# Layer 0's entry: statistics among the mixture's last sums, the first norm taken straight from the mixture's result, the residual written later

## The chip, the cores and the metric

One core of one Trainium2 chip runs one program. The metric is the device time of that program in microseconds (us). The engines are named as the profile names them: PE is TensorE's matmul, PEld its weight load, DVE is VectorE, ACT is ScalarE, POOL is GpSimd, SP is SyncE, which here only issues transfers.

## The reference

A token model in stages, all in float32, for a batch of 2 with 288 tokens of 192 features each: a patch tokenizer, a linear attention, a mixture of 8 experts, then 8 transformer layers, then a second mixture. The place of the change is the seam between the first mixture and the transformer layers:

```python
h = h + _L0_ffn_ref(_layernorm(h, axis=-1), ...)          # the mixture of 8 experts
h = h + _L1_attn_ref(_layernorm(h, axis=-1), ...)         # the 8 layers
# inside _L1_attn_ref:
out = x                                                   # the residual, already normed
for l in range(L):                                        # L = 8
    out = out + _msa(_layernorm(out, ln1_g[l], ln1_b[l]), ...)
    h = _layernorm(out, ln2_g[l], ln2_b[l])
    h = gelu(h @ w1[l].T + b1[l])
    out = out + (h @ w2[l].T + b2[l])
```

Two norms follow each other at that seam: the one whose result is the layers' residual, and layer 0's first.

## The kernel before

Every engine has its own instruction stream, written out by hand in the order in which it runs, and semaphores join the streams. The order of the steps is therefore the order of the code. The 576 tokens lie in six tiles of 96 tokens (TILES = 6, NT = 3 a batch element). `H` holds the running sum of the whole model, `R` the residual of the eight layers, `xn` a normed input, and `mv` and `rstd` a token's mean and variance and the reciprocal root of the latter.

**The mixture's end.** For each expert PE makes the products of `gate`, `up` and `down`. For the last expert `down` makes six tiles of sums in two banks in turn, and DVE adds each to `H` (`add`, L1093, counted by `m_added`). PE's tile i waits for the add of tile i-2.

**The entry to the layers.** DVE takes the statistics of all six tiles of `H` (`norm_stats`, L159 and L164). POOL adds eps and takes the power -1/2 (`norm_rstd`, L170 and L172). DVE writes `R` from `H` (`norm_apply`, L179). Then layer 0's own norm of batch element 0 takes the statistics of `R` (`norm`, L1704 and L1708), POOL makes its `rstd` (L1678, L1680), and DVE writes `xn` (`apply`, L1714).

**Layer 0's projection.** PE turns `xn` (`turn`, L1473), DVE scales it out of the bank to `pT` (L1722), ACT and DVE split `pT` and the weights into a high and a low part (`input_parts` L1620 and L1733, `weight_parts` L1615 and L1727), and PE makes queries and keys (`query`, L1486). ACT and DVE split those (`split`, L1625 and L1740), SP copies them to `qk_stack` (`stack`, L1414), and PE makes the values (`values`, L1497), which DVE takes to `v_ext` (L1746). Then 18 units of a row pass follow (`row`): PE makes scores (L1509) and DVE takes their maxima (`minus_max`, L1753). After them come nine steps of exponentials (`exps`, `scores` L1536, `weigh` L1550).

**The filler.** PE has no work during the two norms, so `idle_products(0, 35)` (L320) gives it 35 products into a bank that nobody reads. The trace records each of them as two instructions.

`begin` holds the entry and layer 0's first half. The loop `body` follows seven times.

Of the kernel before, what the change touches and what calls it, by code (L numbers as in the profile page):

```python
# [19 lines left out]
ALU = mybir.AluOpType  # L20
# [3 lines left out]
B = 2  # L24
D = 192
CH = (128, 64)
TILE = 96
NT = 3
TILES = B * NT
# [17 lines left out]
E1, F1, F1C = 8, 384, 3  # L47

LAYERS, MLP, MLPC = 8, 768, 6
EPS_LN, EPS_RMS = 1e-5, 1e-6  # L50
# [27 lines left out]
def build(nc, a, out):  # L78
# [5 lines left out]
    def sem(name):  # L84
        return ctx.enter_context(nc.semaphore(name))

    with ctx:
# [9 lines left out]
        minus_half = sb("minus_half", [128, TILES])  # L97
        eps5 = sb("eps5", [128, TILES])
        carrier = sb("carrier", [1, 1])
        table_carrier = sb("table_carrier", [1, 1])  # L100
        cols = sb("cols", [128, C_N])
        H = sb("H", [TILE, TILES, D])
        xn = sb("xn", [TILE, TILES, D])
# [27 lines left out]
        def normed_base(norm):  # L131
            return T_NORMS * T_N + (norm - NORM_A) * TILES
# [23 lines left out]
        def norm_stats(dve, step, src, rows, norm):  # L156

            for i in range(TILES):
                last = nc.vector.bn_stats(stats[0:rows[i % NT], i, :], src(i))  # L159
            step(last)  # L160
            nc.vector.memset(carrier[:, :], 0.0)
            for i in range(TILES):
                r = rows[i % NT]
                last = nc.vector.bn_aggr(mv[0:r, i, :], stats[0:r, i, :])  # L164
            last.then_inc(var_ready, 1)

        def norm_rstd(pool, norm, eps, n_step):

            pool.wait_ge(var_ready, norm + 1)
            nc.gpsimd.tensor_tensor(veps[:, :], mv[:, :, 1], eps[:, :], ALU.add).then_inc(pool_step, 1)  # L170
            pool.wait_ge(pool_step, n_step + 1)
            nc.gpsimd.tensor_tensor(rstd[:, :], veps[:, :], minus_half[:, :], ALU.pow).then_inc(rstd_ready, 1)  # L172

        def norm_apply(dve, src, dst, rows, norm):

            dve.wait_ge(rstd_ready, norm + 1)
            for i in range(TILES):
                r = rows[i % NT]
                nc.vector.tensor_scalar(dst(i), src(i), mv[0:r, i, 0:1], rstd[0:r, i:i + 1],  # L179
                                        ALU.subtract, ALU.mult).then_inc(normed, 1)  # L180
# [136 lines left out]
        def idle_products(to, n):  # L317

            for k in range(n):
                nc.tensor.matmul(bank[:, to, 0:128], ident[:, :], ones[:, :], start=True, stop=True)  # L320
# [533 lines left out]

        MIDS = [(m, slice(0, B)) for m in range(F1C - 1)] + [(F1C - 1, slice(b, b + 1)) for b in range(B)]

        def of_expert(t, e):
# [202 lines left out]
        def mix_vector(dve):  # L1062
# [28 lines left out]
            def add(e, i):  # L1091
                dve.wait_ge(down_done, e * TILES + i + 1)
                nc.vector.scalar_tensor_tensor(H[:, i, :], bank[0:TILE, 6 + i % 2, 0:D], m_prob[:, e, i:i + 1], H[:, i, :],  # L1093
                                               ALU.mult, ALU.add).then_inc(m_added, 1)
# [47 lines left out]
            for e in range(1, E1):  # L1142
# [13 lines left out]
                mid(e, 3)  # L1156
                low(e, 2)
                low(e, 3)
            for i in range(TILES):
                add(E1 - 1, i)  # L1160
            dve.wait_ge(m_added, E1 * TILES)

# [2 lines left out]

        def pair(name):  # L1170
            return [sem(f"{name}{b}") for b in range(B)]

        l_qkv_in = sem("l_qkv_in")
        l_pvec_in = sem("l_pvec_in")
        l_mvec_in = sem("l_mvec_in")
        w1_in = sem("w1_in")
        w2_in = sem("w2_in")
        layer_link = sem("layer_link")
        l_var = pair("l_var")
        l_eps = pair("l_eps")  # L1180
        l_rstd = pair("l_rstd")
        l_normed = pair("l_normed")
        l_turned = pair("l_turned")
# [43 lines left out]
        class Steps:  # L1227


            def norm(self, b, n, second): pass  # L1230
            def apply(self, b, n, second): pass
            def turn(self, b, n, second): pass
# [21 lines left out]
            def first_weights(self, k): pass  # L1254
            def load_project(self, n): pass
            def load_mlp(self, n): pass

        def project(s, b, n):

            s.norm(b, n, 0)  # L1260
            s.apply(b, n, 0)
            if b == 0:
                s.weight_parts(n)
            s.turn(b, n, 0)
            s.input_parts(b, n)
            for u in range(QK_UNITS):
                s.query(b, n, u)
                s.split(b, n, u)
            for c in range(2):
                s.stack(b, n, c)  # L1270
            for j in range(NT):
                s.values(b, n, j)

        def mlp(s, b, n, closing=False):

# [83 lines left out]
                    s.collect(b, n, k // NT)  # L1359

        def begin(s):
            project(s, 0, 0)
            half(s, 0, 0, None, 0)

        def body(s, n):
# [100 lines left out]
        def layers_tensor(pe):  # L1466
# [124 lines left out]
                    turn_last(pe, b, (SIDE, SIDE + 1))  # L1591

            s = Tensor()
            idle_products(0, 35)
            pe.wait_ge(presets, PRESETS)
            begin(s)
            with pe.Fori(0, LAYERS - 1) as n:
# [73 lines left out]

        def layers_pool(pool):
            class Pool(Steps):
                def norm(self, b, n, second):
                    t = slice(b * NT, (b + 1) * NT)
                    k = 2 * n + second + 1
                    pool.wait_ge(l_var[b], k)
                    nc.gpsimd.tensor_tensor(veps[:, t], mv[:, t, 1], eps5[:, t], ALU.add).then_inc(l_eps[b], 1)  # L1678
                    pool.wait_ge(l_eps[b], k)
                    nc.gpsimd.tensor_tensor(rstd[:, t], veps[:, t], minus_half[:, t], ALU.pow).then_inc(l_rstd[b], 1)  # L1680

                def turn(self, b, n, second):
                    if second:
                        pool.wait_ge(l_mvec_in, n * 32 + 32)
                        pool.wait_ge(l_normed[b], 2 * NT * n + 2 * NT)
                        t = R[:, b * NT:(b + 1) * NT, :]
                        nc.gpsimd.tensor_tensor(t, t, m_row[:, :].unsqueeze(1).to_broadcast([TILE, NT, D]),
                                                ALU.add).then_inc(r_biased[b], 1)

                def close_norm(self, b):  # L1690
                    last_rstd(pool, b)

            norm_rstd(pool, NORM_R, eps5, NORM_R)
            s = Pool()
            begin(s)
            with pool.Fori(0, LAYERS - 1) as n:
                body(s, n)
            end(s)

        def layers_vector(dve):  # L1700
            class Vector(Steps):
                def norm(self, b, n, second):
                    for i in range(b * NT, (b + 1) * NT):
                        last = nc.vector.bn_stats(stats[0:TILE, i, :], R[:, i, :])  # L1704
                    self.step(last)
                    nc.vector.memset(carrier[:, :], 0.0)
                    for i in range(b * NT, (b + 1) * NT):
                        last = nc.vector.bn_aggr(mv[0:TILE, i, :], stats[0:TILE, i, :])  # L1708
                    last.then_inc(l_var[b], 1)
# [108 lines left out]
            def step(ins):  # L1818
                linked(dve, ins)
            s = Vector()  # L1820
            s.step = step
            nc.vector.tensor_copy(ident_r[:, :], ident[0:TILE, 0:TILE])
            norm_stats(dve, step, lambda i: H[:, i, :], full, NORM_R)
            norm_apply(dve, lambda i: H[:, i, :], lambda i: R[:, i, :], full, NORM_R)
            dve.wait_ge(normed, normed_base(NORM_R + 1))
            begin(s)
            with dve.Fori(0, LAYERS - 1) as n:
                s.step, counted = loop_linker(dve, layer_link, n * LINKS)
# [749 lines left out]
```

## Time and profile before

| | us |
|---|---|
| three runs, median | 1131.12 |
| three runs, lowest and highest | 1123.57, 1131.49 |
| profiled execution, own time | 1134.68 |
| profiled execution, span from first to last instruction | 1132.9 |
| PE busy, share of the span | 1038.0, 92% |
| DVE busy, share of the span | 722.1, 64% |
| mean granted clock of TensorE | 0.969 of full speed |

The rows below come from the profiled execution. Its time is 1.8 us longer than its span, and 3.6 us above the median. The seam between mixture and layers lies at 269 to 293 us of the span. A start is counted in us from the start of the span. In a timeline a row merges like instructions that follow each other, and the bracket tells how long the engine was idle ahead of it and which engine, tile and line ended that.

### The profile page before, as it was taken

The numbers are of one execution on the slowest core, as the hardware profiler recorded it, in microseconds if no ns is written. First come the engines' busy times: TensorE is split into PE (matmuls) and PEld (weight loads), VectorE is DVE, ScalarE is ACT, GpSimd is POOL, SyncE is SP. The second block draws the span as 40 slices with busy tenths as digits, with TensorE's granted clock in tenths as the row PEclk, the third lists the DMA queues.
The fourth block names the chain that finished last, engine by engine and source line by source line (L and its number), as shares of the span: only waits on it lengthen the run. The fifth ranks groups of instructions, "written<-read, shape, count | busy, mean of one in ns | idle before, by whom it ended". The sixth has DMA issues, their size and how long they took to land.

```text
span 1132.9 us, 19854 instructions
## 1 busy us (share of the span) xinstructions
PE 1038.0 (92%) x7215; PEld 812.9 (72%) x7215; DVE 722.1 (64%) x1749; ACT 544.8 (48%) x960; POOL 82.2 (7%) x136
## 2 busy tenths in 40 slices
PE   6988999999799999999999999999999998899998
PEld 3767579998456756766766766766666765799997
DVE  0876468676756666666665666666666665387775
ACT  0453564441255355356356356455445545575552
POOL 1001010000000010010100100100100000100000
PEclk9999969999599999999999999999999999999999
DMA  9300012321121031031031031031031030323200
GB/s 343 93 1 1 1 39 78 94 61 50 48 59 43 7 102 42 6 102 47 0 102 47 0 102 47 0 102 47 0 102 47 0 92 1 113 78 99 63 8 16
DMA packets 36943, 64.77 MB, mean 57 GB/s; under 512 B 7224, under 2 KB 22880, under 8 KB 36128
## 3 DMA queue, kind: packets, MB, share of 16 engines
q1 hardware_dynamic: 36896, 64.13, 20.0%
q8 instruction: 31, 0.51, 0.2%
q14 instruction: 16, 0.13, 0.0%
HBM read 41.78 MB, written 0.44 MB: 37 GB/s over the span
## 4 chain that ended last, share of the span: by engine, by line
PE 75%; DVE 12%; ACT 6%; issue 5%; DMA 1%; POOL 0%; ACTq 0%; SPq 0%; DVEq 0%
PE bank L704 11%; PE bank L900 10%; PE bank L1585 9%; PE bank L1536 8%; PE bank L1550 6%; PE bank L1509 5%; PE bank L968 3%; PE bank L2094 3%; ACT probs L1637 3%; PE bank L1486 2%; PE bank L1473 2%; DVE minus_max L1753 2%; PE bank L1557 2%; PE bank L328 1%; PE bank L2095 1%
## 5 line engine op out<-in xcount | busy, mean ns | idle before, releaser
L1753 DVE TENSOR_REDUCE minus_max<-bank 96x2 fp32r<-96x576 f32 x288 | 211.6, 749 | 73.7 <-PE bank L1509 71.7
L1637 ACT ACTIVATE probs<-bank 96x576 f32<-96x576 f32 x288 | 170.4, 642 | 58.9 <-PE bank L1536 54.6
L1509 PE MATMUL bank<-qk_stack 127*96 127x288 f32 x576 | 163.2, 370 | 10.3 <-DVE minus_max L1753 8.0
L1536 PE MATMUL bank<-qk_stack 128*96 128x288 f32 x576 | 121.5, 323 | 24.8 <-ACT probs L1637 23.5
L1536 PEld LDWEIGHTS bank<-qk_stack 128*96 128x96 f32 x576 | 74.7, 164 | 85.4 <-ACT probs L1637 77.2
L1509 PEld LDWEIGHTS bank<-qk_stack 127*96 127x96 f32 x576 | 86.2, 169 | 48.4 <-DVE minus_max L1753 27.3
L704 PE MATMUL bank<-xT,w 128*128 128x288 f32 x384 | 114.0, 423 | 6.8 <-ACT xT L1610 6.8
L1585 PE MATMUL bank<-w,hidT 128*96 128x192 f32 x576 | 110.1, 328 | 0.7 <-ACT hidT L1644 0.7
L1550 PE MATMUL bank<-probs,v_ext 128*32 128x288 f32 x1152 | 100.6, 421 | 2.3 <-ACT probs L1637 0.4
L1585 PEld LDWEIGHTS bank<-w,hidT 128*96 128x96 f32 x576 | 89.2, 163 | 4.0 <-issue 2.8
L1644 ACT ACTIVATE hidT<-bank,m_cols 128x288 f32<-128x288 f32 x96 | 48.1, 502 | 84.4 <-PE bank L704 84.4
L704 PEld LDWEIGHTS bank<-xT,w 128*128 128x128 f32 x384 | 69.8, 196 | 22.7 <-issue 6.8
L1610 ACT ACTIVATE xT<-bank,m_cols 128x288 f32<-128x288 f32 (+1 forms) x32 | 17.1, 584 | 99.2 <-PE bank L1473 99.2
L900 PE MATMUL bank<-xA_parts,gate_up_parts 128*128 128x288 f32 x288 | 56.9, 308 | 2.7 <-DVE gate_up_parts L1073 1.5
L1630 ACT ACTIVATE shift_rows<-bank 6x288 fp32r<-6x288 f32 x32 | 12.5, 392 | 88.7 <-PE bank L1520 88.7
L2207 ACT ACTIVATE mid<-bank,b_cols 128x576 f32<-128x576 f32 (+1 forms) x49 | 31.9, 666 | 40.2 <-PE bank L900 40.0
L2269 DVE TENSOR_TENSOR hid_low<-mid,hid_high 128x576 fp32r<-128x576 f32 (+1 forms) x61 | 37.0, 628 | 21.7 <-ACT hid_high L2187 21.3
L1678 POOL TENSOR_TENSOR veps<-mv,eps 128x3 f32<-128x3 f32 x32 | 6.3, 196 | 592.0 <-DVE mv L1708 592.0
L900 PEld LDWEIGHTS bank<-xA_parts,gate_up_parts 128*128 128x128 f32 x288 | 45.9, 198 | 3.1 <-issue 1.6
L1740 DVE SCALAR_TENSOR_TENSOR qk_parts<-bank,p_cols,qk_parts 96x288 fp32r<-96x288 f32 x64 | 30.2, 509 | 27.4 <-ACT qk_parts L1625 27.4
L1550 PEld LDWEIGHTS bank<-probs,v_ext 128*32 128x32 f32 x1152 | 22.7, 108 | 31.0 <-ACT probs L1637 13.5
L1714 DVE TENSOR_SCALAR xn<-R,mv,rstd 96x192 f32<-96x192 f32 x96 | 30.6, 372 | 21.2 <-POOL rstd L1680 21.2
(327 smaller groups left out, 1928.1 us busy)
## 6 DMA issues: line engine op xcount, KB each, us to landing
qk_stack<-qk_parts SPq DMA_DIRECT2D x96, 216.0 KB, 3.6
w<-in_w SPq DMA_DIRECT2D x12, 576.0 KB, 5.0
w<-in_w_a SPq DMA_DIRECT2D x12, 384.0 KB, 4.3
patches<-in_patches SPq DMA_DIRECT2D x4, 1024.0 KB, 10.0
gate_up_w<-in_gate_up_a SPq DMA_DIRECT2D x8, 384.0 KB, 3.2
gate_up_w<-in_gate_up_b SPq DMA_DIRECT2D x16, 192.0 KB, 3.8
w<-in_w_b SPq DMA_DIRECT2D x16, 192.0 KB, 4.5
down_w<-in_down SPq DMA_DIRECT2D x8, 288.0 KB, 2.8
```

What stands on the lines that cost most here:

```text
L704: last = nc.tensor.matmul(out_ap, lhs(c), rhs(c), start=(c == 0), stop=(c == 1))
L900: last = nc.tensor.matmul(out_ap, w, x, start=(k == 0), stop=(k == len(passes) - 1))
L968: last = nc.tensor.matmul(bank[0:TILE, 6 + i % 2, 0:D], hid_of(e)[:, x * F1C + c, b, tokens], down_of(e)[:, w, c, :], start=(c == 0 and x ...
L1509: last = nc.tensor.matmul(bank[0:TILE, 2 * (u % 2) + r, 0:TOK], qk_stack[0:SHIFT_ROW, b, 2 * g + r, 0, j * TILE:(j + 1) * TILE], qk_stack[ ...
L1536: last = nc.tensor.matmul(bank[0:TILE, 2 * (u % 2) + r, 0:TOK], qk_stack[:, b, 2 * g + r, 1, t * TILE:(t + 1) * TILE], qk_stack[:, b, 2 * ...
L1550: last = nc.tensor.matmul(bank[32 * r:32 * r + 32, 4 + quad % 2, 0:TOK], v_ext[:, b * NT + t, 4 * quad + r, :], probs[:, (2 * k + r // 2) ...
L1585: last = nc.tensor.matmul(bank[0:TILE, SIDE + j % 2, 0:D], hidT[:, c, j * TILE:(j + 1) * TILE], w2[:, c, :], start=(c == 0), stop=(c == ML ...
L1637: nc.scalar.activation(probs[0:TILE, u % 4, :, :], bank[0:TILE, 2 * (u % 2):2 * (u % 2) + 2, 0:TOK], ACT.Exp, scale=float(DH) ** -0.5).the ...
L1644: nc.scalar.activation(hidT[:, m, :], bank[:, SIDE + m % 2, 0:TOK], ACT.Gelu, bias=m_cols[:, M_B1 + m:M_B1 + m + 1]).then_inc(gelu_ready[b ...
L1753: nc.vector.tensor_reduce(minus_max[:, j, 2 * g:2 * g + 2], bank[0:TILE, 2 * (u % 2):2 * (u % 2) + 2, 0:TOK], AX.X, ALU.max, negate=True). ...
L2094: nc.tensor.matmul(to, high, parts[:, :, c, :], start=(c == 0), stop=False)
L2269: nc.vector.tensor_tensor(hid2_low[:, m, b, :], mid2[:, m, b, :], hid2_high[:, m, b, :].bitcast(F32), ALU.subtract).then_inc(hid2_lo, 1)
```

## The change

- The mixture's last six adds are no longer one block. Batch element 0's statistics stand between them. Its mean and variance are ready while two adds are still to come, and DVE itself makes the argument of the root.
- Layer 0's first norm is no longer computed from `R`. The variance of a normed row is v/(v+eps), so norm after norm has the closed form (H - mean) * (v*(1+eps) + eps*eps)^(-1/2). DVE writes `xn` straight from `H` by it (`entry_norm`), for batch element 0.
- `R` is written later: tiles 0 to 2 after `input_parts` (`entry_residual(0)`), tiles 3 to 5 after `values` (`entry_residual(1)`). POOL's `rstd` for it is made after `xn`.
- The filler goes from 35 products to 3.
- `stack` of the first half stands right behind its two splits in the code. Only SP does anything in `stack`, so no engine's order changes by that.

```diff
-            for i in range(TILES):
-                add(E1 - 1, i)
-            dve.wait_ge(m_added, E1 * TILES)
+            def entry_stats(i):
+                dve.wait_ge(m_added, (E1 - 1) * TILES + i + 1)
+                return nc.vector.bn_stats(stats[0:TILE, i, :], H[:, i, :])
+            def entry_aggregate(b, last):
+                step(last)
+                nc.vector.memset(carrier[:, :], 0.0)
+                for i in range(b * NT, (b + 1) * NT):
+                    last = nc.vector.bn_aggr(mv[0:TILE, i, :], stats[0:TILE, i, :])
+                return last
...
+            entry_aggregate(0, entry_stats(2)).then_inc(l_var[0], 1)
+            dve.wait_ge(l_var[0], 1)
+            nc.vector.tensor_scalar(veps[:, 0:NT], mv[:, 0:NT, 1], 1.0 + EPS_LN, EPS_LN * EPS_LN, ALU.mult, ALU.add).then_inc(l_eps[0], 1)
...
         def begin(s):
-            project(s, 0, 0)
+            s.entry_norm()
+            s.weight_parts(0)
+            s.turn(0, 0, 0)
+            s.input_parts(0, 0)
+            s.entry_residual(0)
...
+            for j in range(NT):
+                s.values(0, 0, j)
+            s.entry_residual(1)
             half(s, 0, 0, None, 0)
...
-            idle_products(0, 35)
+            idle_products(0, 3)
...
 class Pool(Steps):
+                def entry_norm(self):
+                    pool.wait_ge(l_eps[0], 1)
+                    nc.gpsimd.tensor_tensor(rstd[:, 0:NT], veps[:, 0:NT], minus_half[:, 0:NT], ALU.pow).then_inc(l_rstd[0], 1)
+                    pool.wait_ge(l_normed[0], NT)
+                    norm_rstd(pool, NORM_R, eps5, NORM_R)
...
-            norm_rstd(pool, NORM_R, eps5, NORM_R)
...
 class Vector(Steps):
+                def entry_norm(self):
+                    dve.wait_ge(l_rstd[0], 1)
+                    for i in range(NT):
+                        nc.vector.tensor_scalar(xn[:, i, :], H[:, i, :], mv[0:TILE, i, 0:1], rstd[0:TILE, i:i + 1],
+                                                ALU.subtract, ALU.mult).then_inc(l_normed[0], 1)
+                def entry_residual(self, b):
+                    dve.wait_ge(rstd_ready, NORM_R + 1)
...
-            norm_stats(dve, step, lambda i: H[:, i, :], full, NORM_R)
-            norm_apply(dve, lambda i: H[:, i, :], lambda i: R[:, i, :], full, NORM_R)
-            dve.wait_ge(normed, normed_base(NORM_R + 1))
```

DVE's instructions before, from the last expert's six adds to the first row maxima:

```order
L1093 SCALAR_TENSOR_TENSOR H<-bank,m_prob,H 96x192 x6
L1822 CAST ident_r<-ident 96x96
L159 BN_STATS stats<-H 96x6 x6
L161 MEMSET carrier 1x1
L164 BN_AGGR mv<-stats 96x2 x6
L179 TENSOR_SCALAR R<-H,mv,rstd 96x192 x6
L1704 BN_STATS stats<-R 96x6 x3
L1706 MEMSET carrier 1x1
L1708 BN_AGGR mv<-stats 96x2 x3
L1714 TENSOR_SCALAR xn<-R,mv,rstd 96x192 x3
L1727 TENSOR_TENSOR qk_w_parts<-l_qkv_w,qk_w_parts 128x384
L1722 TENSOR_SCALAR pT<-bank,p_cols 96x288 x2
```

Now the same stretch begins with adds and statistics in turn, from the last expert's second add on:

```order
L1167 BN_STATS stats<-H 96x6
L1171 MEMSET carrier 1x1
L1173 BN_AGGR mv<-stats 96x2 x3
L1184 TENSOR_SCALAR veps<-mv 128x3
L1099 SCALAR_TENSOR_TENSOR H<-bank,m_prob,H 96x192 x2
L1167 BN_STATS stats<-H 96x6 x3
L1171 MEMSET carrier 1x1
L1173 BN_AGGR mv<-stats 96x2 x3
L1862 CAST ident_r<-ident 96x96
L1731 TENSOR_SCALAR xn<-H,mv,rstd 96x192 x3
L1767 TENSOR_TENSOR qk_w_parts<-l_qkv_w,qk_w_parts 128x384
L1762 TENSOR_SCALAR pT<-bank,p_cols 96x288 x2
```

The first row above is tile 2's statistics, ahead of which stand four adds with the statistics of tiles 0 and 1 between them. Of the instructions ahead of `xn`, the six writes of `R` and the three statistics of `R` are gone.

DVE's instructions now, from `pT_parts` to the maxima, where `R` is written:

```order
L1773 TENSOR_TENSOR pT_parts<-pT,pT_parts 96x288 x2
L1737 TENSOR_SCALAR R<-H,mv,rstd 96x192 x3
L1780 SCALAR_TENSOR_TENSOR qk_parts<-bank,p_cols,qk_parts 96x288 x4
L1786 TENSOR_TENSOR v_ext<-bank,p_row 96x12x16 x3
L1737 TENSOR_SCALAR R<-H,mv,rstd 96x192 x3
L1793 TENSOR_REDUCE minus_max<-bank 96x2 x18
```

Before, nothing stood at the two places of `R`.

POOL's instructions before, at the seam (`rstd` of `R`, then layer 0's own for batch element 0):

```order
L170 TENSOR_TENSOR veps<-mv,eps 128x6
L172 TENSOR_TENSOR rstd<-veps,minus_half 128x6
L1678 TENSOR_TENSOR veps<-mv,eps 128x3
L1680 TENSOR_TENSOR rstd<-veps,minus_half 128x3
```

And now:

```order
L1697 TENSOR_TENSOR rstd<-veps,minus_half 128x3
L170 TENSOR_TENSOR veps<-mv,eps 128x6
L172 TENSOR_TENSOR rstd<-veps,minus_half 128x6
```

Layer 0's power comes first, its addition of eps is gone, and the pair of six columns stands behind it.

## Rows read from the trace of the kernel before

**Rows 1.** The page's chain of work that ended last: shares by engine

```profile
PE 75%; DVE 12%; ACT 6%; issue 5%; DMA 1%; POOL 0%; ACTq 0%; SPq 0%; DVEq 0%
```

**Rows 2.** That chain in order of time, 260 to 312 us: start, length, what

```profile
273.89 1.56 DVE stats L159 x6
...
276.36 1.34 POOL rstd L172
...
281.16 0.86 POOL rstd L1680
...
282.05 0.39 DVE xn L1714
...
288.72 3.61 DMA qk_stack<-qk_parts
```

**Rows 3.** DVE's timeline: start us, length us, instruction, idle ahead

```profile
273.24 0.41 DVE L1093 SCALAR_TENSOR_TENSOR H<-bank,m_prob,H 96x192 f32<-96x192 f32 x1 [0.40 <-PE bank L968]
273.69 0.20 DVE L1822 CAST ident_r<-ident 96x96 fp32r<-96x96 f32 x1
...
277.73 1.83 DVE L179 TENSOR_SCALAR R<-H,mv,rstd 96x192 f32<-96x192 f32 x6 [1.72 <-POOL rstd L172]
279.59 0.88 DVE L1704 BATCH_NORM_STATS2 stats<-R 96x6 f32<-96x192 f32 x3
...
280.60 0.21 DVE L1708 BATCH_NORM_AGGREGATE mv<-stats 96x2 f32<-96x6 f32 x2
282.05 0.95 DVE L1714 TENSOR_SCALAR xn<-R,mv,rstd 96x192 f32<-96x192 f32 x3 [1.24 <-POOL rstd L1680]
...
284.53 0.94 DVE L1733 TENSOR_TENSOR pT_parts<-pT,pT_parts 96x288 fp32r<-96x288 f32 x2
286.64 0.52 DVE L1740 SCALAR_TENSOR_TENSOR qk_parts<-bank,p_cols,qk_parts 96x288 fp32r<-96x288 f32 x1 [1.17 <-ACT qk_parts L1625]
...
292.92 2.11 DVE L1753 TENSOR_REDUCE minus_max<-bank 96x2 fp32r<-96x576 f32 x3 [1.05 <-PE bank L1509]
```

**Rows 4.** DVE's timeline at another norm, 150 to 156 us

```profile
152.62 0.17 DVE L1098 TENSOR_SCALAR veps<-mv 128x6 f32<-128x6 f32 x1
```

**Rows 5.** PE's timeline

```profile
273.04 8.00 PE L320 MATMUL bank<-ones,ident 128*128 128x128 f32 x70
282.56 0.86 PE L1473 MATMUL bank<-ident,xn 96*96 96x96 f32 x6 [1.52 <-DVE xn L1714]
285.04 1.75 PE L1486 MATMUL bank<-pT_parts,qk_w_parts 128*96 128x288 f32 x6 [1.62 <-DVE pT_parts L1733]
...
310.43 1.33 PE L1536 MATMUL bank<-qk_stack 128*96 128x288 f32 x4 [1.41 <-ACT probs L1637]
...
312.81 1.28 PE L1536 MATMUL bank<-qk_stack 128*96 128x288 f32 x4
...
319.01 1.04 PE L1486 MATMUL bank<-pT_parts,qk_w_parts 128*96 128x288 f32 x6
...
322.71 0.77 PE L1536 MATMUL bank<-qk_stack 128*96 128x288 f32 x4
...
324.44 0.77 PE L1536 MATMUL bank<-qk_stack 128*96 128x288 f32 x4
```

**Rows 6.** Windows: length, busy PE, PEld, DVE, ACT, POOL, clock, DMA share, GB/s

```profile
284.00:286.00 2.00, 0.96 (x4) 0.96 (x5) 1.42 (x4) 0.89 (x2) 0.00 (x0) 0.54 0.00 0
...
298.00:300.00 2.00, 1.76 (x6) 0.85 (x5) 1.75 (x3) 0.00 (x0) 0.00 (x0) 0.50 0.00 0
...
314.00:316.00 2.00, 2.00 (x19) 1.17 (x18) 0.24 (x1) 0.83 (x2) 0.00 (x0) 0.78 0.04 8
```

**Rows 7.** DVE and POOL side by side, timeline near the end

```profile
982.84 0.99 DVE L2019 TENSOR_TENSOR up_parts<-w,up_parts 128x384 fp32r<-128x384 f32 x2
...
983.00 0.89 POOL L1970 TENSOR_TENSOR veps<-mv,eps 128x3 f32<-128x3 f32 x1 [16.12 <-DVE mv L1795]
```

**Rows 8.** ACT's timeline

```profile
273.29 0.52 ACT L1615 ACTIVATE qk_w_parts<-l_qkv_w 128x384 fp32r<-128x384 f32 x1 [4.81 <-PE bank L968]
```

More of the change, by code:

```diff
@@ L852, in build, with pair @@
         m_added = sem("m_added")
+        def pair(name):
+            return [sem(f"{name}{b}") for b in range(B)]
+        l_var = pair("l_var")
+        l_eps = pair("l_eps")
         MIDS = [(m, slice(0, B)) for m in range(F1C - 1)] + [(F1C - 1, slice(b, b + 1)) for b in range(B)]
@@ L1158, in mix_vector @@
                 low(e, 3)
-            for i in range(TILES):
-                add(E1 - 1, i)
-            dve.wait_ge(m_added, E1 * TILES)
-        def pair(name):
-            return [sem(f"{name}{b}") for b in range(B)]
+            def entry_stats(i):
[7 more added lines that the diff above has]
+                return last
+            add(E1 - 1, 0)
+            add(E1 - 1, 1)
+            entry_stats(0)
+            add(E1 - 1, 2)
+            entry_stats(1)
+            add(E1 - 1, 3)
+            entry_aggregate(0, entry_stats(2)).then_inc(l_var[0], 1)
+            dve.wait_ge(l_var[0], 1)
+            nc.vector.tensor_scalar(veps[:, 0:NT], mv[:, 0:NT, 1], 1.0 + EPS_LN, EPS_LN * EPS_LN, ALU.mult, ALU.add).then_inc(l_eps[0], 1)
+            add(E1 - 1, 4)
+            add(E1 - 1, 5)
+            for i in (3, 4):
+                entry_stats(i)
+            entry_aggregate(1, entry_stats(5)).then_inc(var_ready, 1)
         l_qkv_in = sem("l_qkv_in")
@@ L1178, in build @@
         layer_link = sem("layer_link")
-        l_var = pair("l_var")
-        l_eps = pair("l_eps")
         l_rstd = pair("l_rstd")
@@ L1227, in build, with entry_norm, entry_residual @@
         class Steps:
+            def entry_norm(self): pass
+            def entry_residual(self, b): pass
             def norm(self, b, n, second): pass
@@ L1256, in load_mlp @@
             def load_mlp(self, n): pass
[L1258 to L1272, printed above, removed]
         def mlp(s, b, n, closing=False):
@@ L1361, in begin @@
         def begin(s):
-            project(s, 0, 0)
+            s.entry_norm()
[3 more added lines that the diff above has]
+            s.entry_residual(0)
+            for c in range(2):
+                for u in (2 * c, 2 * c + 1):
+                    s.query(0, 0, u)
+                    s.split(0, 0, u)
+                s.stack(0, 0, c)
+            for j in range(NT):
+                s.values(0, 0, j)
+            s.entry_residual(1)
             half(s, 0, 0, None, 0)
@@ L1701, in layers_vector @@
             class Vector(Steps):
+                def entry_norm(self):
[5 more added lines that the diff above has]
+                    dve.wait_ge(rstd_ready, NORM_R + 1)
+                    for i in range(b * NT, (b + 1) * NT):
+                        nc.vector.tensor_scalar(R[:, i, :], H[:, i, :], mv[0:TILE, i, 0:1], rstd[0:TILE, i:i + 1],
+                                                ALU.subtract, ALU.mult).then_inc(normed, 1)
+                    if b == 1:
+                        dve.wait_ge(normed, normed_base(NORM_R + 1))
                 def norm(self, b, n, second):
```

## The prediction

> **What bounds the kernel now.** I read the chain of work that ended last first, since it tells which engine's time is the program's time. PE carries 75% of it, DVE 12%, POOL next to nothing [rows 1]. The change touches neither of PE's large groups, so the question is what the seam costs. The same chain in order of time shows it [rows 2]: once the last add has started (273.24 us [rows 3]), it goes through the statistics of `H`, POOL's root, the writes of `R`, the statistics of `R`, POOL's root again, and `xn` from 282.05. The reader is to see that for 8.8 us, from 273.24 to 282.05, nothing but DVE and POOL in turn carries the end, and that PE is busy in that time only with its filler [rows 5]. Every microsecond taken from this stretch shifts all that follows, if nothing else is late behind it. The DVE timeline [rows 3] gives durations and the idle time that moved work can use. The windows [rows 6] give TensorE's clock.
>
> **The last adds.** DVE's add takes 0.41 and idles 0.40 ahead of it for PE's next sums [rows 3]; the six adds stand like that, one each 0.81 us. Three statistics of `R` take 0.88 together, one about 0.35 alone. 0.41 + 0.35 = 0.76 fits in 0.81, so the statistics of tiles 0 and 1 are free, behind the adds of tiles 1 and 2. PE is not held, since its tile i waits only for add i-2. Counted back from the last add at 273.24, add 3 still starts at 271.6. Tile 2's statistics then run from 272.06 to 272.40. The three aggregates need 0.35 (280.47, the end of the statistics, to 280.81 in the rows of `R`), which gives 272.75. The new veps instruction costs 0.17 in its six-column form [rows 4], with its two waits 0.2, which gives 272.95. Add 4 moves from 272.4 to there, nobody but DVE waits for it, and add 5 starts about 273.35 instead of 273.24. DVE is free of adds at 273.75 instead of 273.65, so this part costs 0.1.
>
> **From the last add to xn.** What is left ahead of `xn` is three statistics (0.88), their aggregates (0.35 + 0.05) and the cast of ident_r, 0.20 from its start to the chain's next row [rows 2, 3]. 273.75 + 0.88 + 0.40 + 0.20 gives 275.2. The root for batch element 0 doesn't bind: POOL gets its argument at 272.95 and needs 0.86 for a three-column root [rows 2], so it is done at about 273.9, under the adds. Gone from the chain are three statistics of `H`, the six-column root (1.72 of DVE's idle), 1.83 of writing `R`, the statistics and aggregates of `R` (1.23) and the second wait (1.24) [rows 3]. `xn` starts at 275.2 instead of 282.05. **The term is 6.85 us.**
>
> **What hides the residual.** `R` now costs twice three writes at 0.95, the price of the three `xn` writes [rows 3]. The first three stand between `pT_parts` and the first low part of `split`, where DVE idles 1.17 for ACT [rows 3]. 0.95 fits with 0.2 left. Queued behind them are the `split` instructions, for which SP's copy of the low part waits, and after it the rows. The other three stand behind `v_ext`, where DVE idles 1.05 for the first scores, which wait for the copies to `qk_stack` (3.61 us in flight [rows 2]). 0.95 plus its own closing wait of about 0.05 fits with 0.05 left. I take both at nothing. If a cover is gone, either costs at most its 0.95, 1.9 in all.
>
> **POOL's six-column root.** It starts when `xn` is done, 276.15, and takes about 0.2 for the addition and 1.34 [rows 2], so 277.8 with its waits. `R` needs it at 278.65, the end of `pT_parts` in the shifted time. Beside it DVE splits the weights, an instruction with two inputs from SBUF. The rows near the end show what that does to POOL: its 0.2 us addition took 0.89 and ended as DVE's pair of such instructions did, 983.89 against 983.83 [rows 7]. Here the weights end at 276.65, so the addition is stretched by about 0.4 and the root is ready at 278.2, still 0.4 early. The other end, a root that runs beside `pT_parts` and is held for all its 0.94, gives 279.2 and moves `R` by 0.5, of which 0.2 is covered: 0.3 us. I take nothing, since in the shifted time the root is done ahead of `pT_parts`' second half even if stretched by 0.4.
>
> The Trainium skill (GPSIMD Engine Reference, Key points) says that GpSimd shares its SBUF interfaces with VectorE and contends with instructions that have two SBUF inputs. By it both pairs beside POOL would be charged, and the sum would be 6.55 instead of 6.85. The stretched addition of the rows agrees with it.
>
> **The filler.** 35 products took 8.00 us, so three take 0.7 and end at 273.9. Before, the filler ended 1.0 us ahead of `xn` (281.04 to 282.05); now it is 1.3 (273.9 to 275.2). In the profile the clock fell to half at about 284.1 (a stretch of 2 us at 0.54 has 0.16 us at full), when PE had had nothing but six transposes since the filler [rows 5, 6]. It stayed at half for the first queries (1.75 for six, against 1.04 at full clock at 319 us) and for most of the rows, and came back at about 314.9, in gapless work of PE [rows 6]. So the filler bought only the transposes. They ended 2.4 us behind the filler (283.42) and now end 2.7 behind it (276.6): nearly the same place. Bounds: nothing, or the doubling of their 0.86. I take 0.05, by the clock's fall behind them before.
>
> The Trainium skill (TensorE: Matmul & The Clock Gate, Part 1) says that the throttled state is the default and that activity releases it, a rule that speaks against taking filler out. By it I would charge the transposes, up to 0.86, and the sum would be 6.0.
>
> **Other queues.** SP's order is unchanged, ACT's too. ACT's split of the weights waits only for the mixture's last sums. The weights of layer 0 came in long before. The loop bodies hold the same instructions and nothing in them waits for a moment of the seam, so the gain is carried to the end.
>
> **The sum.** 6.85 - 0.05 = 6.8. Against the profiled execution's own time that is 1134.68 - 6.8 = 1127.9 (span 1126.1). The median of the runs is 3.6 below that execution, and the same saving gives 1131.12 - 6.8 = **1124.3**.
>
> **The rivals.**
> - *The clock lasts less.* TensorE drops to half ahead of the transposes, and returns a step or two of exponentials later. For: 32 products fewer. Against: `xn` follows the filler as closely as before. Price: 0.86 for the transposes at most, and about 0.6 a step (2.4 us from one step's scores to the next at half, 1.7 at full [rows 5], more where a step holds queries): 2 to 3 us, which gives 1127.
> - *The clock lasts more.* The seam comes at another moment and the half-speed stretch of 284 to 315 us is mostly missed. Worth 15 row units at 0.1 (0.70 a unit in the first three, at full [rows 3]; at half DVE's maxima wait for PE, some 0.8), about 1.5 of steps and 1.0 of queries: some 4.3 us with rounding up, which gives 1120.0.
> - *The covers fail.* Both writes of `R` and the root end on the path: 1.9 + 0.3, which gives 1126.5.
> - *It doesn't shorten the chain.* Something hidden arrives as late as `xn` did. Nothing in the trace of DVE, ACT or SP shows such a thing: ACT's weights are ready at 273.8 [rows 8]. It would give 1131.
> - *Slower than before.* The one mechanism is the clock: PE stays at half not until 315 but into the first loop body, where it has work for the whole time. Each step of exponentials so lost costs 0.6, each row unit with its share of the MLP an estimated 1.2 (PE has it full there). Three units and six steps make 7.2, so it decides from a return about 18 us (six steps of 2.4 and three units) later than it was. Time: 1131.5 to 1135. Against it: the clock came back in gapless work at 314 to 316 [rows 6], and the same work stands there after the change.
>
> **How the numbers follow.** The forecast gets 0.62, the clock that lasts less 0.12, the one that lasts more 0.11, the failed covers 0.09, the unshortened chain 0.03 and slower 0.03. The range reaches down to the fastest run of before less the saving, 1123.57 - 6.8 = 1116.8, and up to the highest run less the part that the worst covers and clock leave, 1131.49 - 2.3 = 1129.2. About 1%, 11.3 us, is what a measurement of this kernel can tell from no change; three runs of before lie 7.9 apart. Faster by over 1% needs 1119.8 or less, the better clock with a low median: 0.10. Slower by over 1% needs 1142.4, of which the slower case holds little: 0.02 with what a measurement adds. The rest, 0.88, is within 1%.
>
> **What would show it.** In the profile after: `xn` 1.9 to 2.1 us behind the last expert's last product (was 8.8 behind the last add's start); POOL's three-column root finished about the end of the last add; no idle time of DVE ahead of `xn` named to POOL; under 0.3 us idle ahead of the first `split` and of the first `minus_max`; the addition of L170 longer than 0.2; the clock at half from about 277, at full again about 308. The forecast is wrong if DVE waits ahead of the first `R`, if PE's last six tiles spread out, or if the second half-speed stretch has another length.

## The result and the profile after

| | before | changed |
|---|---|---|
| median of 20 runs, us | 1129.76 | 1124.83 |
| lowest and highest, us | 1123.35, 1137.62 | 1116.87, 1135.70 |
| ratio, 95% interval | | 0.9941 (0.9916 to 0.9966) |

The ratio says 0.6% faster, which would be 6.7 us, with 3.8 and 9.5 as the ends of the interval. It leaves out the changed kernel's slowest execution (1135.70). The medians of the twenty lie 4.9 us apart and their means 4.0, so the size in the whole time is not settled to better than a few us. That it is faster is settled: this interval and the one of the later timing both lie below 1. The forecast was 1124.3 us, 6.8 us less, and within 1%.

The profiled execution of the changed kernel took 1135.70 us, 1.0 more than that of the kernel before. It was late before the seam: the mixture's last product on PE ended at 277.9 us instead of 273.2. In this execution TensorE was at half clock for 37.6 us ahead of 268 us instead of 23.9, in stages that the change doesn't touch. So the two traces are compared by distances inside the seam, counted from the end of that last product:

| distance from the mixture's last product to | before | changed |
|---|---|---|
| S1, the start of `xn` | 8.85 | 1.60 |
| S2, the start of the first row maximum | 19.72 | 12.65 |
| the start of the first exponentials | 36.53 | 29.53 |
| S3, SP's first load for the next layer | 55.03 | 48.40 |

The chain that ended last, from the page of the profile, shares by engine, for the changed kernel [rows 1]:

```profile
PE 76%; DVE 11%; ACT 6%; issue 4%; DMA 1%; ACTq 0%; POOL 0%; SPq 0%; DVEq 0%
```

Its chain in order of time, at the seam [rows 2]:

```profile
277.92 0.41 DVE H L1099
278.34 0.79 DVE stats L1167 x3
...
279.56 0.30 DVE xn L1731
280.00 0.87 PE bank L1494 x6
...
285.99 3.59 DMA qk_stack<-qk_parts
```

No root of POOL stands in it any more, no `R`, and no statistics of `R`. Between the last add and `xn` there are 1.6 us of DVE's own work.

DVE's timeline of the changed kernel [rows 3, 4]:

```profile
276.64 0.35 DVE L1167 BATCH_NORM_STATS2 stats<-H 96x6 f32<-96x192 f32 x1
...
277.37 0.17 DVE L1184 TENSOR_SCALAR veps<-mv 128x3 f32<-128x3 f32 x1
277.45 0.89 DVE L1099 SCALAR_TENSOR_TENSOR H<-bank,m_prob,H 96x192 f32<-96x192 f32 x2
278.26 0.86 DVE L1167 BATCH_NORM_STATS2 stats<-H 96x6 f32<-96x192 f32 x3
...
279.39 0.17 DVE L1862 CAST ident_r<-ident 96x96 fp32r<-96x96 f32 x1
279.48 0.95 DVE L1731 TENSOR_SCALAR xn<-H,mv,rstd 96x192 f32<-96x192 f32 x3
...
282.83 0.95 DVE L1737 TENSOR_SCALAR R<-H,mv,rstd 96x192 f32<-96x192 f32 x3
283.91 0.52 DVE L1780 SCALAR_TENSOR_TENSOR qk_parts<-bank,p_cols,qk_parts 96x288 fp32r<-96x288 f32 x1
...
288.64 0.95 DVE L1737 TENSOR_SCALAR R<-H,mv,rstd 96x192 f32<-96x192 f32 x3
290.53 1.42 DVE L1793 TENSOR_REDUCE minus_max<-bank 96x2 fp32r<-96x576 f32 x2 [0.94 <-PE bank L1530]
```

The reader is to see where the idle times went. Ahead of `xn` stood 1.24 of waiting for POOL; there is none now. Ahead of the first low part stood 1.17 [rows 3]. The first three writes of `R` fill it, and the low part starts 0.03 behind the end of ACT's high part (283.88), as it did before (286.61 and 286.64). The second three stand ahead of the maxima and still leave 0.94 there. POOL's timeline shows the root of three columns under the two last adds, and the pair of six columns behind `xn`:

```profile
277.62 0.86 POOL L1697 TENSOR_TENSOR rstd<-veps,minus_half 128x3 f32<-128x3 f32 x1 [104.71 <-DVE veps L1184]
280.51 0.45 POOL L170 TENSOR_TENSOR veps<-mv,eps 128x6 f32<-128x6 f32 x1 [2.04 <-DVE xn L1731]
281.04 1.32 POOL L172 TENSOR_TENSOR rstd<-veps,minus_half 128x6 f32<-128x6 f32 x1
```

PE's timeline [rows 5], and the windows of 2 us with the granted clock as the third number from the end [rows 6]:

```profile
277.72 0.85 PE L320 MATMUL bank<-ones,ident 128*128 128x128 f32 x6
280.00 0.86 PE L1494 MATMUL bank<-ident,xn 96*96 96x96 f32 x6 [1.43 <-DVE xn L1731]
282.48 1.59 PE L1507 MATMUL bank<-pT_parts,qk_w_parts 128*96 128x288 f32 x6 [1.62 <-DVE pT_parts L1773]
```

```profile
282.00:284.00 2.00, 1.52 (x6) 1.19 (x6) 1.83 (x6) 0.92 (x2) 0.36 (x1) 0.67 0.00 0
...
286.00:288.00 2.00, 1.44 (x13) 1.01 (x12) 1.36 (x3) 0.61 (x2) 0.00 (x0) 0.97 1.00 275
...
292.00:294.00 2.00, 1.82 (x7) 1.15 (x6) 1.61 (x3) 0.00 (x0) 0.00 (x0) 0.50 0.03 8
...
312.00:314.00 2.00, 2.00 (x17) 1.19 (x10) 0.18 (x1) 0.51 (x1) 0.00 (x0) 0.65 0.00 0
```

TensorE's clock does nearly what it did before: full through the transposes, half (1.2 of 2.4 GHz) from the first queries, half through most of the rows, and full again at about 313.4, in gapless work. That is 35.5 us behind the mixture's last product, where it was 41.7 before. In both traces it is at full for 3.4 us in between. Here that stretch covers the values (286.1 to 289.5). Before, it covered the last values and the first three row units (291.0 to 294.4). The stretches at half add up to 27.3 us between 268 and 330 us in both.

### The profile page after: what moved, and what is told of

Read it like the earlier page. It is cut to its first block, busy times and chain, and to the rows that moved or that the text cites. A ratio compares the mean times of both kernels' runs of the same rounds, so it can differ in the third digit from the quotient of the medians.

```text
span 1134.0 us, 19722 instructions
## 1 busy us (share of the span) xinstructions
PE 1039.4 (92%) x7151; PEld 809.2 (71%) x7151; DVE 720.9 (64%) x1744; ACT 544.8 (48%) x960; POOL 82.2 (7%) x135
## 4 chain that ended last, share of the span: by engine, by line
PE 76%; DVE 11%; ACT 6%; issue 4%; DMA 1%; ACTq 0%; POOL 0%; SPq 0%; DVEq 0%
PE bank L704 12%; PE bank L906 10%; PE bank L1606 9%; PE bank L1557 8%; PE bank L1571 6%; PE bank L1530 5%; PE bank L974 3%; PE bank L2131 3%; ACT probs L1658 3%; PE bank L1494 2%; PE bank L1507 2%; DVE minus_max L1793 2%; PE bank L1578 2%; PE bank L2132 1%; PE bank L328 1%
## 5 line engine op out<-in xcount | busy, mean ns | idle before, releaser
L704 PE MATMUL bank<-xT,w 128*128 128x288 f32 x384 | 116.3, 429 | 6.8 <-ACT xT L1631 6.8
L1818 DVE TENSOR_TENSOR R<-R,bank 96x192 f32<-96x192 f32 x48 | 16.8, 350 | 43.8 <-PE bank L1606 43.8
```

What stands on the lines that cost most here:

```text
L704: last = nc.tensor.matmul(out_ap, lhs(c), rhs(c), start=(c == 0), stop=(c == 1))
```

## The experiments

Twelve runs. Nine of them have one timed execution each, which tells nothing at differences of this size; only their traces are used. The theory: the gain is the shorter chain of DVE and POOL ahead of `xn`, and what was moved lies under waits. The main rival: the filler and TensorE's clock decide what the seam is worth. S1, S2 and S3 come from one trace each. From S1 to S2 four traces of nearly the same code (the changed kernel twice, without filler, and with late statistics) agree within 0.3 us. S3 differs by 0.5 between the two traces of the changed kernel.

### The filler alone, both ways

```diff
 # a_fill35 (changed kernel)        # a_fill0 (changed kernel)        # b_fill3 (kernel before)
-            idle_products(0, 3)
+            idle_products(0, 35)   # a_fill0: (0, 0); b_fill3: 35 -> 3
```

> The changed kernel with 35 filler products behind the mixture, as before, instead of 3. Measure: distances from the end of the mixture's last product to the start of xn (S1), to the first row maximum (S2) and to the first load of the next layer's weights by SP (S3); before 8.83, 19.7, 54.9 us, changed 1.59, 12.6, 48.3. My theory, that the chain of norms was the seam and that the filler had to shrink with it: S1 stays at 1.6, but the transposes of xn stand behind the filler on PE and start at 8.0 instead of 2.1, so S2 is 18.5 and S3 some 54, nearly all the gain lost. Rival, that filler is what keeps TensorE at full clock: the clock stays full into the queries and S2 is 17.5 or less, S3 under 53.

> The changed kernel with no filler at the seam. My theory: the clock falls behind the transposes with or without 3 products; S1 1.6, S2 12.6 plus or minus 0.3, S3 48.3 plus or minus 1. Rival (clock): PE is idle from the last product on, the transposes and queries run at half, S2 is 13.5 to 14.

> The kernel before with 3 filler products instead of 35, nothing else. My theory (the filler bought at most the transposes): S1 8.8, S2 19.7 to 20.6, S3 54.9 to 55.8. Rival (clock): TensorE stays at half from before the transposes and comes back later, S3 57 or more.

| | S1 | S2 | S3 | us at half clock, 268 to 330 |
|---|---|---|---|---|
| before | 8.85 | 19.72 | 55.03 | 27 |
| b_fill3 | 8.86 | 20.26 | 55.36 | 38 |
| changed | 1.60 | 12.65 | 48.40 | 27 |
| a_fill0 | 1.60 | 12.79 | 48.18 | 31 |
| a_fill35 | 1.59 | 17.46 | 53.37 | 27 |

PE's timeline of a_fill35, and of b_fill3 (one row):

```profile
274.81 8.00 PE L320 MATMUL bank<-ones,ident 128*128 128x128 f32 x70
...
282.65 0.66 PE L1494 MATMUL bank<-ident,xn 96*96 96x96 f32 x6
284.93 1.04 PE L1507 MATMUL bank<-pT_parts,qk_w_parts 128*96 128x288 f32 x6 [1.62 <-DVE pT_parts L1773]
```

```profile
282.25 1.17 PE L1473 MATMUL bank<-ident,xn 96*96 96x96 f32 x6 [8.68 <-DVE xn L1714]
```

In the kernel before, 32 filler products fewer cost 0.54 us at S2 and 0.33 at S3. The clock fell ahead of the transposes there, and they took 1.17 instead of 0.86. Ten more microseconds at half clock were nearly free, because PE was idle in most of them. In the changed kernel no filler at all costs nothing that shows. With 35 products PE comes to the transposes 5.5 us later (7.7 behind the last product instead of 2.1), and S2 loses 4.8. That is less than the 5.9 that I expected. The transposes came 0.35 earlier than I had it and took 0.66 us instead of 0.86, and the clock was full through the queries, six products 1.04 us instead of 1.6 to 1.75. S2 met the rival's number (17.5 or less) and S3 lay between the two. So both hold: a filler block as long as the old chain takes back 5.0 of the 6.6 us at S3, and a full clock at the queries gives some back. From the end of the transposes to the first maximum it is 9.13 us here, against 9.56 to 9.83 in four others (the changed kernel twice, without filler, with late statistics): 0.4 to 0.7, about half of what the 1.4 of my next expectation took from this run.

### The residual

```diff
 def begin(s):
             s.entry_norm()
+            s.entry_residual(0)
+            s.entry_residual(1)
             s.weight_parts(0)
...
             s.input_parts(0, 0)
-            s.entry_residual(0)
...
-            s.entry_residual(1)
```

> The changed kernel with all six writes of the residual right behind xn instead of in DVE's two waits. My theory (the two waits hide the residual at no cost, and POOL's six-column root is hidden under the weights' split): here DVE waits about 1.7 for that root and then writes for 1.8, so S1 stays 1.6 and S2 goes from 12.6 to 16.1. Rival (the covers already cost something in the changed kernel, or the residual was never worth moving): S2 13.5 to 14.5.

Measured: S1 1.60, S2 16.35, S3 51.98. DVE's timeline of this run:

```profile
282.49 1.82 DVE L1737 TENSOR_SCALAR R<-H,mv,rstd 96x192 f32<-96x192 f32 x6 [1.72 <-POOL rstd L172]
```

The wait for the six-column root (1.72) and the six writes (1.82) both come onto the path, 3.7 us at S2, 3.6 at S3. The theory expected 16.1 and the rival at most 14.5. All that the two cost on the path came on top, so in the changed kernel both are hidden.

The run shows one thing more. DVE is idle here while POOL makes the addition ahead of that root:

```profile
280.86 0.20 POOL L170 TENSOR_TENSOR veps<-mv,eps 128x6 f32<-128x6 f32 x1 [2.03 <-DVE xn L1731]
```

It takes 0.20 us. In the changed kernel, with the weights' split beside it, it took 0.45.

### Each half of the change alone

```diff
 # a_late_stats (changed kernel)
+            for i in range(TILES):
+                add(E1 - 1, i)
             entry_stats(0)
             entry_stats(1)
             entry_aggregate(0, entry_stats(2)).then_inc(l_var[0], 1)
...
-            idle_products(0, 3)
+            idle_products(0, 8)
 # b_early_stats (kernel before)
+            add(E1 - 1, 0)
+            for i in range(1, TILES):
+                add(E1 - 1, i)
+                entry_stats(i - 1)
+            last = entry_stats(TILES - 1)
...
-            norm_stats(dve, step, lambda i: H[:, i, :], full, NORM_R)
...
-            idle_products(0, 35)
+            idle_products(0, 29)
```

> The changed kernel, but all six adds first and batch element 0's statistics behind them; closed form and later residual stay (8 filler products). My theory: of the 7.2 us that S1 lost, the early statistics are worth about 1.6 (the root of three columns is no longer under the adds, DVE has three statistics more behind them) and the closed form with the later residual 5.6: S1 3.2, S2 14.2. Rival (the whole gain is the closed form, DVE is bound by its own work either way): S1 under 2.3.

> The kernel before with tiles 0 to 4's statistics between the last adds and nothing else of the change (29 filler products). My theory: five of six statistics are hidden under the adds, S1 goes from 8.85 to 7.5, S2 from 19.7 to 18.4. Rival (statistics between the adds hold up PE's last sums through the wait on the add of tile i-2): the last six tiles take longer than 4.55 us by 0.3 or more, and S2 stays above 19.

| | S1 | S2 | S3 |
|---|---|---|---|
| a_late_stats | 2.92 | 14.16 | 50.07 |
| b_early_stats | 7.56 | 17.96 | 52.94 |

The early statistics are worth 1.32 us at S1 in the changed kernel (2.92 to 1.60) and 1.29 in the kernel before (8.85 to 7.56), the same both ways. In b_early_stats the mixture's last 48 products took 4.55 us as ever, so statistics between the adds hold PE up nowhere, and that rival falls. Its S2 of 17.96 is 0.5 better than its S1 explains; its first six queries ran at full clock, in 1.03 us. With the run on the residual the 7.1 us at S2 divide into early statistics 1.3, the residual out of the path 3.7 (16.35 to 12.65), and 2.1 as the rest, for the second norm's statistics and root. No run took these two out alone. Their rows before, 1.23 and 1.24, make 2.5, so the rest is of the right size and 0.4 short of them.

### Filler where PE waits

```diff
 # a_keep (changed kernel)
+            def fill(self, k): idle_products(4, k)                    # on PE alone
...
             s.turn(0, 0, 0)
+            s.fill(6)
...
                     s.query(0, 0, u); s.split(0, 0, u)
+                s.fill(1 if c else 2)
...
                 s.values(0, 0, j)
+            s.fill(6)
...
                     last.then_inc(row_scores[b], 1)
+                    if isinstance(n, int) and n == 0 and b == 0:
+                        self.fill(1)                                  # a_keep_head: 0
...
 def scores(self, b, n, k):
+                    if isinstance(n, int) and n == 0 and b == 0 and k == 1:
+                        self.fill(5)                                  # a_keep_head: 0
```

> The changed kernel with filler products in PE's waits of the seam instead of a block ahead of it: 6 behind the transposes, 2 and 1 between the queries, 6 behind the values, one behind each of the 18 row units and 5 ahead of the second step's scores. Theory from the run with 35 products (a full clock through the queries was worth 1.4 us ahead of the rows): the clock stays full to the second step and beyond, S2 11.6 to 12.3, the distance from the mixture's last product to the first exponentials 29.5 to about 27, S3 48.3 to 44.5. Rival (the filler's own time on PE, 0.23 each, is in the way of the work behind it, and the clock falls all the same): S3 48.5 or more.

> Filler only ahead of the rows (behind transposes, between queries, behind values), none behind the row units or ahead of the second step. Theory (what lets the clock fall in the rows is that PE waits for DVE there): S2 11.8, the clock falls in the row pass, S3 46 to 47.5. Rival (once at full, the row pass holds the clock by itself): S3 44 or less.

| | S2 | first exponentials | S3 | us at half, 268 to 330 |
|---|---|---|---|---|
| changed | 12.65 | 29.53 | 48.40 | 27 |
| a_keep | 11.80 | 26.21 | 43.03 | 2 |
| a_keep_head | 11.88 | 27.82 | 46.85 | 17 |

DVE's timeline of a_keep:

```profile
287.31 12.31 DVE L1804 TENSOR_REDUCE minus_max<-bank 96x2 fp32r<-96x576 f32 x18 [0.73 <-PE bank L1537]
```

And of a_keep_head:

```profile
286.45 6.16 DVE L1804 TENSOR_REDUCE minus_max<-bank 96x2 fp32r<-96x576 f32 x9 [0.81 <-PE bank L1537]
292.87 1.42 DVE L1804 TENSOR_REDUCE minus_max<-bank 96x2 fp32r<-96x576 f32 x2 [0.26 <-PE bank L1537]
```

Windows of a_keep_head:

```profile
288.00:290.00 2.00, 1.47 (x7) 0.70 (x7) 2.00 (x4) 0.00 (x0) 0.00 (x0) 1.00 0.02 6
294.00:296.00 2.00, 2.00 (x10) 1.18 (x9) 1.71 (x3) 0.40 (x1) 0.00 (x0) 0.50 0.00 0
```

And of a_keep:

```profile
290.00:292.00 2.00, 2.00 (x14) 1.59 (x13) 2.00 (x4) 0.00 (x0) 0.00 (x0) 1.00 0.00 0
```

With a filler product behind each row unit, the 18 maxima run without a gap, 0.68 us each. Without it they do so for nine, in which PE waits for DVE in each unit (1.47 of 2 us busy). Then the clock falls, and DVE waits for PE, 0.82 a unit. So the row pass does not hold the clock by itself. The seam is 5.4 us shorter by filler in the waits, of which 1.5 are there without the row filler (4.8 and 1.0, if one counts from the second trace of the changed kernel, below). DVE, not PE, sets the pace of the rows at full clock, which is why a product more of PE's costs nothing.

### Statistics of batch element 1 in the split's wait

```diff
 # c_rest_later (changed kernel)
-            for i in (3, 4):
-                entry_stats(i)
-            entry_aggregate(1, entry_stats(5)).then_inc(var_ready, 1)
...
                 s.stack(0, 0, c)
+                if c == 0:
+                    s.entry_rest()          # DVE: those statistics and aggregates
...
 # POOL: the residual's root in two halves, columns 0 to 2 behind xn, 3 to 5 behind entry_rest
```

> The changed kernel with batch element 1's statistics moved behind the second low part of the queries' split, where DVE idles 1.0 us, and the residual's roots made in two halves. My theory (DVE's own three statistics and aggregates are what is left ahead of xn, the root is ready at 0.6): S1 1.6 to 0.6, S2 12.6 to 11.8 to 12.0, since 1.25 us of work go into a wait of 1.0; S3 47.5. Rival (the moved work delays the split's third low part and with it the copies, and eats what it gives): S2 12.5 or more.

Measured: S1 0.65, S2 12.06, S3 47.57. DVE's timeline of this run:

```profile
281.27 0.86 DVE L1745 BATCH_NORM_STATS2 stats<-H 96x6 f32<-96x192 f32 x3
...
282.41 0.48 DVE L1801 SCALAR_TENSOR_TENSOR qk_parts<-bank,p_cols,qk_parts 96x288 fp32r<-96x288 f32 x1
```

S1 gave its 0.95 and S2 kept 0.6 of it. The third low part starts 1.57 behind the second (280.84 to 282.41) instead of 1.52 (284.63 to 286.15 in the changed kernel), so the wait held nearly all of the moved work. Two traces of the changed kernel lie 0.12 apart at S2, and this one 0.5 to 0.6 below them. (The block of filler ahead of the transposes is two products here and one in d_both below, instead of three. Even without any the changed kernel's S2 was 12.79, so this doesn't bear on it.)

### Timed

The four kernels on one chip, in the same rounds.

> The changed kernel itself, for comparison on the same chip with the three that follow. Expected: 0.994 of the kernel before, between 0.990 and 0.998; S1 1.6, S2 12.4 to 12.9, S3 47.9 to 48.6.

> The kernel with filler in PE's waits of the seam, timed. Theory: the seam's 5.4 us less than the changed kernel's (S3 43.0 against 48.4) are time of the program: 0.989 of the kernel before, 5 us under the changed kernel. Rival (what the seam gains is given back in the layers, or the clock falls there instead): 0.994, as the changed kernel.

> Filler in PE's waits and batch element 1's statistics behind the second low part together. At full clock DVE's wait there is only 0.9, for 1.25 us of work, so I expect less of the second part than alone: S2 11.3 to 11.6 (11.8 with the filler alone), S3 42.5, time within 0.5 us of the kernel with filler alone. If the covers are gone at full clock: S2 11.8 or more, no gain.

| | median, us | lowest, highest | ratio to before, 95% | mean clock of the runs | S2 | S3 |
|---|---|---|---|---|---|---|
| before (29 runs) | 1134.37 | 1123.47, 1139.98 | | 0.969 | | |
| after_again (12) | 1127.90 | 1116.62, 1132.30 | 0.9938 (0.9898 to 0.9978) | 0.969 | 12.53 | 47.87 |
| a_keep_timed (12) | 1122.68 | 1117.48, 1132.05 | 0.9927 (0.9885 to 0.9969) | 0.979 | 12.09 | 43.32 |
| d_both (12) | 1123.30 | 1117.85, 1125.89 | 0.9910 (0.9873 to 0.9948) | 0.979 | 11.10 | 42.32 |

The changed kernel repeats its 0.6%. Both variants beat the kernel before. Against the changed kernel their medians are 5.2 and 4.6 us lower, as the seam says, but the means of the twelve runs only 2.2 and 2.9 (1126.0 to 1123.8 and 1123.1), and the intervals of the ratios overlap. That they are faster than the changed kernel is therefore shown in the seam of each trace and not settled in the whole time by these numbers alone.

An estimate from each run's mean clock speaks for it. A run's time follows its mean clock closely (last section). Filler in the waits raises that clock by itself: 27.3 us fewer at half are 0.0122 of it. With that taken off, one slope for all kernels puts a_keep_timed 4.4 us and d_both 5.4 us below the changed kernel at equal clock, each give or take 1.0. The seams say 4.6 and 5.6 (S3 47.87 to 43.32 and 42.32). The estimate takes it that the seam's clock was in each run as in the one trace.

d_both has the shortest seam, S2 11.10, where I expected 11.3 to 11.6. So the expectation that the moved statistics give less at full clock was wrong. They gave 0.7 to 1.0 there (from 11.80 and 12.09), and 0.5 to 0.6 alone.

## Why the prediction was right

The mechanism was right: the chain shortened where the prediction said, to within 0.4 us of its term, and no rival came true. That the median came within 0.5 us of the forecast is in part luck. The forecast took 6.8 us off 1131.12, a median of three runs. The median of twenty is 1129.76, which would have given 1123.0. And the twenty changed runs lie only 4.9 us below it.

- **The last adds.** Statistics between them were free, as worked out: add 2 and 3 followed each other by 0.81 with a statistic between. The add of tile 4 and 5 came as a pair of 0.89. The 0.1 that I charged here didn't come: the last add starts 0.04 behind the last product, as it did before.
- **From the last add to `xn`.** The term was 6.85 and measured 7.25. The sum put `xn` 2.0 us behind the last product, and it was 1.6. The difference is three small pieces. The statistics start 0.38 behind the last product, while the pair still runs (278.26, the pair ends at 278.34), where I took 0.55. From there to the cast it is 1.13, where I took 1.28. The cast cost 0.09 where I took 0.20. That last one was misread: the timeline before has the statistics of `H` start 0.12 behind the cast.
- **The residual.** The first cover had 0.2 left by my sum. In the trace the writes end at 283.78 and the first low part starts at 283.91, 0.1 behind; in the second trace and in a_fill0 0.30 were left. The second cover had 0.05 left by my sum and showed 0.94 in this trace, against my sign of under 0.3, but 0.19 in the second trace, 0.17 in a_fill0 and 0.22 in a_late_stats. In this trace the values ran at full clock (1.61 us instead of 2.03) and ended earlier, while the rows still waited for the copies to land.
- **POOL's six-column root.** The addition was stretched from 0.20 to 0.45, where I took 0.4 more. The root was ready at 282.36, 0.47 ahead of `R` (I said 0.4). Its last 0.4 us ran beside `pT_parts`, and it took 1.32 us, as long as in a_res_first with nothing beside it. The Trainium skill's sentence (GPSIMD Engine Reference, Key points) on instructions with two SBUF inputs holds for the addition (0.45 beside the split, 0.20 without it). Charging the root as well would have been wrong here.
- **The filler.** That it bought no more than the transposes holds in the kernel before, by b_fill3: 0.3 us there and at S3. The Trainium skill's rule (TensorE: Matmul & The Clock Gate, Part 1), that activity releases the throttle, fits b_fill3 (half from 277.0, with PE idle since 273.6), a_fill35 (full into the queries) and a_keep (2 us at half). For the changed kernel its charge of up to 0.86 didn't come: the transposes took 0.86 with three products and with none, since `xn` follows the last product so closely.
- **The rivals.** The covers that fail are excluded by a_res_first. The clock that lasts more I sized at 4.3 us; made to happen in a_keep, it is 5.4 at S3 (4.6 in the second trace, against the second of the changed kernel). Most of what my estimate lacked lies in the row units: 18 of them took 12.31 us instead of 14.67, which is 2.4, where I had 1.5. Ahead of the rows it was 0.85 (I had 1.0), and from the first exponentials to S3 2.05 (I had 1.5). The slower case, in which the rows' half clock lasts into the first loop body, showed in none of the fourteen traces. It was full again by 317.2 us at the latest, ahead of S3 in each.
- **Carried to the end.** Of the 7.07 us at S2, 6.6 were left at S3 in the first trace, and the second has 7.2 at both. From S3 to the end of the span it was 804.7 us before and 804.5 in the second trace, each with 18 to 19 us at half clock there, and 807.7 in the first, with 25. Nothing shows that any of the gain is given back, though this comparison is good to 2 us only: a_keep_head, with 19 us at half there, has 802.3. The two profiled executions close in the same way: 4.7 us lost ahead of the seam, 6.6 gained in it, 3.0 lost behind it with the clock, 1.1 in all.

## What to carry to other kernels

Where two norms follow each other, the second one's variance follows from the first's, and the second can be computed from the same source while the first's result is written in a wait further on. When the chain that filler covered is cut, cut the filler with it: it stands in order ahead of the real work (a_fill35 lost 5.0 us of 6.6). And in this kernel filler paid in the waits where TensorE fell to half clock while it was still needed, not in the idle stretch ahead of them: 38 products in waits saved 4.6 to 5.4 us of the seam, 35 instead of 3 in a block saved a third of a microsecond in the kernel before. In the rows it cost nothing, since DVE sets the pace there at full clock.

## What was not expected of the hardware

- **The spread of the times goes with TensorE's clock.** Over the 29 runs of the kernel before, a run's time falls by 9.4 us for each 0.01 of mean granted clock, and that line explains 95% of the variance (from 0.980 at 1123.47 us to 0.961 at 1139.98). At a mean clock of 0.970 the lines of the 12 timed runs of the changed kernel and of these 29 stand at 1125.3 and 1132.0, 6.7 us apart, which is sharper than the medians or the means. Two kernels can be compared so only where the change itself leaves the clock alone, as here, with 27.3 us at half in the seam of both. For a_keep_timed the same line gives 1132.8, slower than the changed kernel, because its own filler raised the clock. 0.01 of clock is 22.6 us at half, so one such microsecond costs 0.42 us over the whole program, and in the seam, where PE waits for others, only 0.17 to 0.22 (27 and 25 us fewer for 4.6 and 5.4).
- **The same code gets different stretches at half clock.** Ahead of 268 us, in code that all kernels share, the traces show 24, 31 or 38 us at half. The mixture's last product ends by it: at 272.5 to 273.4 us, at 274.5 to 275.5, or at 277.9 to 278.2. What chooses between them no run shows.
- **A GpSimd addition was held by a VectorE instruction of two SBUF inputs, the power was not.** The six-column addition took 0.45 us beside the weights' split, which ran from 280.35 to 280.90, and ended at 280.96. In a_res_first, with VectorE idle, the same addition took 0.20. The power behind it took 1.32 in both.
